# Residual tiles fetched and biased earlier in an attention block, and the next image's statistics moved by two turns

### What is the reference?

```python
xf = x.reshape(B, L, C)                       # 16, 1024, 512
qkv = group_norm(xf, gamma, beta) @ w_qkv + b_qkv
q, k, v = jnp.split(qkv, 3, axis=-1)
q, k, v = (heads(q) * factor, heads(k) * factor, heads(v))
scores = jnp.einsum('bhqd,bhkd->bhqk', q, k)
attn = jax.nn.softmax(scores, axis=-1)
out = jnp.einsum('bhqk,bhkd->bhqd', attn, v)
out = out.transpose(0, 2, 1, 3).reshape(B, L, C)
h = out @ w_out + b_out
return (xf + h).reshape(B, H, W, C)
```

### What was edited?

For each output tile at turn w, the fetch of the residual tile moves from turn w - 1 to w - 3, and the bias addition, now a job of its own, from w to w - 2. The loads and transposes of the next image and its statistics come two turns earlier, up to the variance; the scale and the normalization come one turn earlier, so that the scale falls in the turn after the variance and no longer in the same.

```diff
         for tt in range(TT):
-            put(at - 30 + tt if b else -30, "x_load", b, tt)
-            put(at - 28 + tt, "x", b, tt)
+            put(at - 32 + tt if b else -32, "x_load", b, tt)
+            put(at - 30 + tt, "x", b, tt)
             put(at - 14 + tt + 4 * (tt // 4) if b else tt - 7, "v", b, tt)
             w = at + IMAGE_TURNS + 2 + tt + 4 * (tt // 4)
             if b == BATCH - 1:
                 w = at + IMAGE_TURNS + tt
-            put(w - 1, "residual", b, tt)
+            put(w - 3, "residual", b, tt)
+            put(w - 2, "res_bias", b, tt)
             put(w, "out", b, tt)
             put(w + 1, "store", b, tt)
         for ct in range(CT):
-            put(at - 24 + ct // 2, "statistics", b, ct, 0)
-            put(at - 20 + ct // 2, "statistics", b, ct, 1)
-            put(at - 16 + ct // 2, "normalize", b, ct)
-        put(at - 18, "group_mean", b)
-        put(at - 17, "group_var", b)
-        put(at - 17, "scale", b)
+            put(at - 26 + ct // 2, "statistics", b, ct, 0)
+            put(at - 22 + ct // 2, "statistics", b, ct, 1)
+            put(at - 17 + ct // 2, "normalize", b, ct)
+        put(at - 20, "group_mean", b)
+        put(at - 19, "group_var", b)
+        put(at - 18, "scale", b)
...
-                elif kind == "out":
+                elif kind == "res_bias":
                     n = out_no(job[1], job[2])
                     if n == 0:
                         wait_taken(pool, ("bias",))
```

### What does the profiler show before the change?

The page is one execution under the profiler, slowest core; times in us unless marked ns, Lnnn a source line. Parts: engine busy times, 40 slices in busy tenths (PEclk is TensorE's granted clock), DMA queues, the critical chain, the costliest instruction groups (busy, mean ns, idle before and its releaser), DMA issues. The chain is left out here.

```text
span 4339.4 us, 52395 instructions
## 1 busy us (share of the span) xinstructions
PE 4133.1 (95%) x17480; PEld 1914.3 (44%) x17480; DVE 2887.7 (67%) x4039; ACT 2184.1 (50%) x2881; POOL 2453.6 (57%) x1178
## 2 busy tenths in 40 slices
PE   7899999999999999999999999999999999999998
PEld 3444444444444444444444444444444444444443
DVE  3766667666666666766667666676666667666665
ACT  2555554555555454554545545555454554545543
POOL 0655555555555555555555555555555555555556
PEclk9999999999999999999999999999999999999999
DMA  1102112121111201102111020211202112021111
GB/s 66 47 23 71 40 44 60 28 74 33 47 57 33 72 30 54 55 28 76 30 57 50 25 80 29 60 44 39 72 23 64 45 43 64 28 69 37 40 50 62
DMA packets 170597, 211.32 MB, mean 49 GB/s; under 512 B 87008, under 2 KB 87008, under 8 KB 170336
## 3 DMA queue, kind: packets, MB, share of 16 engines
q1 hardware_dynamic: 169184, 203.77, 15.8%
q10 hardware_dynamic: 1152, 4.19, 0.2%
HBM read 172.76 MB, written 35.13 MB: 48 GB/s over the span
## 5 line engine op out<-in xcount | busy, mean ns | idle before, releaser
L786 POOL TENSOR_TENSOR key_sum<-key_sum,prob 128x1024 f32<-128x1024 f32 x768 | 1817.3, 2366 | 1303.7 <-ACT prob L558 1246.8
L660 DVE TENSOR_REDUCE mx<-tops 128x1 f32<-128x512 f32 x1024 | 702.5, 686 | 1129.7 <-PE tops L437 1129.5
L558 ACT ACTIVATE prob<-prob 128x1024 f32<-128x1024 f32 x1024 | 1081.3, 1056 | 622.2 <-DVE prob L650 621.2
L650 DVE TENSOR_TENSOR prob<-scores,shift 128x1024 f32<-128x1024 f32 x1024 | 1243.8, 1215 | 7.8 <-POOL key_sum L786 3.8
L450 PE MATMUL pv<-prob,v 128*64 128x512 f32 x4096 | 998.1, 608 | 1.7 <-ACT prob L558 1.7
L564 ACT ACTIVATE tops<-tops 128x512 f32<-128x512 f32 x1024 | 611.3, 597 | 745.0 <-PE tops L437 735.9
L519 PE MATMUL item<-xn,wqkv 128*128 128x512 f32 x2016 | 928.5, 603 | 1.4 <-ACT v L605 1.4
L667 DVE TENSOR_REDUCE mx<-tops 128x1 f32<-128x512 f32 x1024 | 649.7, 676 | 0.0
L783 POOL TENSOR_TENSOR key_sum<-prob 128x1024 f32<-128x1024 f32 x128 | 302.1, 2360 | 526.0 <-ACT prob L558 526.0
L519 PEld LDWEIGHTS item<-xn,wqkv 128*128 128x128 f32 x2016 | 364.1, 191 | 499.6 <-issue 496.5
L519 PE MATMUL item<-wout,o 128*128 128x512 f32 x1032 | 496.9, 626 | 17.8 <-DVE res L744 7.6
(11 more groups left out here) (60 smaller groups left out, 2083.5 us busy)
## 6 DMA issues: line engine op xcount, KB each, us to landing
shift<-shift_dram SPq DMA_DIRECT2D x128, 512.0 KB, 4.0
res<-in_x SPq DMA_DIRECT2D x134, 256.0 KB, 3.0
rec<-rec_dram SPq DMA_DIRECT2D x256, 128.0 KB, 2.9
out<-res SPq DMA_DIRECT2D x128, 256.0 KB, 2.0
xt<-in_x SPq DMA_DIRECT2D x122, 256.0 KB, 2.7
wqkv<-in_w_qkv ACTq DMA_DIRECT2D x4, 768.0 KB, 8.8
shift_dram<-mrow SPq DMA_DIRECT2D x128, 4.0 KB, 2.1
den_dram<-den SPq DMA_DIRECT2D x128, 4.0 KB
```

The lines of the kernel that those rows point to most:

```text
L558: act.activation(prob[:, s % NP, :], prob[:, s % NP, :], ACT.Exp, scale=SCALE).then_inc(s_exp, 1)
L650: dve.tensor_tensor(prob[:, s % NP, :], scores[:, s % 2, :, :].rearrange("p e q -> p (e q)"), shift[:, j % 2, :], ALU.subtract).then_inc(s ...
L660: dve.tensor_reduce(mx[:, j % 2, 0, t, kh:kh + 1], tops[:, 0, :], AX_X, ALU.max).then_inc(s_top_0, 1)
L786: pool.tensor_tensor(total, total, prob[:, s % NP, :], ALU.add).then_inc(s_sum, 1)
```

### How long did it take before?

| | |
|---|---|
| median of 3 runs | 4347.19 us (4338.05 to 4349.9) |
| the profiled execution's own time | 4341.16 us |
| its span | 4339.4 us |
| TensorE busy | 4133.1 us, 95% |
| VectorE busy | 2887.7 us, 67% |
| GpSimd busy | 2453.6 us, 57% |
| ScalarE busy | 2184.1 us, 50% |
| mean granted clock of TensorE | 0.991 |

### What happened to the run time?

The changed kernel takes 4163.95 us (median of 4 runs, 4163.38 to 4166.82), beside 4342.8 us for the kernel before in 4 runs (4338.05 to 4349.9).

The account below looks back on a forecast made before the run. TensorE, busy 95% of the span, was taken to set the pace, so only its idle counted: about 130 us off, 4 us back in the tail, -126 us or 4221 us; predicted 4222 us, range 4195 to 4270.

Parts of the forecast that it names:

- About 130 of 138 us of TensorE's visible idle go: From 365 to 4290 us, TensorE's 138.2 us of idle behind VectorE's maximum was to shrink by about 130 us.
- the three places counted: TensorE's visible idle from 365 to 4290 us, all waits for VectorE's maximum: 62.9 + 43.4 + 31.9 = 138.2 us.
- The work on every engine stays the same: Whole kernel: the change only moves jobs between turns, so no engine's work changes; no time was entered for it.
- the forecast gain of 126 us: Whole kernel: about 130 us of TensorE idle removed, 4 us given back in the tail, so -126 us.
- The scale one turn later finds the inverse deviation done: Next image's statistics: scale one turn after the variance, ending VectorE's 57.1 us of waiting, 14 times 4.1 us each.
- The shared turns of transposes and projection cause no stall: Four turns per image still shared; no such stall seen in q or k item turns with VectorE work as long.
- The tail gives back 4 us: At the end: two bias additions, 2.49 us together, hold the first projection; the last divide is held too; 4 us.
- The 1 to 2 us for the last divide: In the tail: its transfers queue behind fetches that wait for stores, holding it an estimated 1 to 2 us.
- The feared loss, shift rows delayed behind the earlier fetches: Ordered queue: two blocks per image start over 4 us late, 32 x 4.1 = 131 us and more; slower, chance 0.02.
- The 4365 us named for that case: Whole kernel's time if earlier fetches delayed the shift rows and the gain was lost: about 4365 us.

### Why was the prediction right in direction and too small?

**The main cause.** GpSimd's bias addition to the residual tile came late, behind the key sums of its turn. VectorE, which works in order, waited for it, and then emptied a bank of PSUM too late for TensorE: the maxima bank, which the row maxima of the scores share with the next image's transposes. With the residual fetch and the bias addition moved alone, the kernel takes 4212.4 us beside 4340.1: 128 of the 179 us. The statistics part alone gives 52 us (4287.9), and the two add up.

**"About 130 of 138 us of TensorE's visible idle go": right.** TensorE's idle over the span fell by 134.5 us, from 206.3 to 71.8; in the steady stretch, from 365 us to the last image's tail, its waits for the maxima went from 138 us at the three places counted to 10.4.

**"The work on every engine stays the same", so the idle is the whole gain: this step failed.** The instructions stayed the same, their time did not: TensorE's busy time fell by 42.6 us, which the sum put at nothing. That is most of the 53 us between the forecast gain of 126 us and the measured 179. (Another 8.5 us are idle: 134.5 us fell, where the forecast had 126 after the tail; 6.8 us of it were waits before the group means, which the 138 us left out.)

Most of the 42.6 us is the clock. Behind a long wait TensorE mostly ran at the lower clock level for a while: in the kernel before, a wait of 3.18 us was followed by 3.94 us at a mean granted clock of 0.53 to 0.61, and the projection of an output tile took 4.92 us instead of 3.70. Two runs with the same extra work on VectorE, in one piece or in two halves per image, show it apart: TensorE's idle was 122.1 and 120.8 us, but with one wait of 3.45 us per image the busy time was 27.2 us higher than with two of 1.6 to 1.7 us, and the kernel 29.4 us slower. Over the whole kernel the mean clock rose from 0.991 to 0.998 with the change; an estimate from these, (1 - 0.991) x 4339 - (1 - 0.998) x 4162, makes 31 of the 42.6 us.

The rest goes with the number of waits. With the statistics part alone the mean clock was 0.998 too, yet TensorE waited 117 times in the steady stretch instead of 20, and its busy time was 21.4 us above that of the changed kernel (4111.9 against 4090.5): about 0.2 us per wait at most. The kernel before had 91 such waits, 71 more than the changed one, so up to some 15 us. This share is an estimate; what a wait costs apart from the clock was not isolated. The slow projection stood in the trace that the prediction was made from, right behind the very transpose whose 3.18 us of idle it quotes.

The Trainium skill, "TensorE: Matmul & The Clock Gate", section "What's actually happening", says that the throttled state is the default and that activity releases it, at one of two rates; the 0.50 after the 3.45 us wait and the 1.00 after the 1.68 us one agree with two rates.

**"The scale one turn later finds the inverse deviation done": true, but the wait that it removes was not the price.** The wait did vanish. But with the scale put back into the variance's turn, VectorE waited 47.7 us again and the kernel took only 11 us more (4175.3). With mean, variance, scale and normalization back in their old turns, and all else as changed, it took 4212.9 us, 49 us more, at 57.0 us of waiting. In the old turn GpSimd divides the attention output right behind the inverse deviation, the scale's multiplication of 128 x 4 elements on VectorE takes 1.22 us instead of 0.16, and the inverse deviation itself starts 0.66 us later after the variance; the maximum that TensorE needs came 3.28 us late instead of 1.22. Which of these weighs most was read from two timelines, not tried apart, and the scale one turn later with the rest in its old place was not tried either.

**"The shared turns of transposes and projection cause no stall": right.** TensorE has no wait at the transposes left in the steady stretch.

**"The tail gives back 4 us": right in mechanism, and near in size.** From the start of the last matmul on the probabilities to the end, the tail grew from 49.4 us (4290.03 to 4339.4) to 52.2 (4110.07 to 4162.3), 2.9 us. The first projection's wait for the divide grew from 7.36 to 9.62 us and that for the last divide from 0.78 to 2.16 us, as forecast; the first projection itself took 5.42 us instead of 6.16, which the sum did not have. The 1 to 2 us for the last divide were given without the rows behind them; the trace after shows 1.4.

**The feared loss, shift rows delayed behind the earlier fetches, did not come:** one wait of 2.3 us at the last block, nothing elsewhere. The 4365 us named for that case do not follow from the sum given with it: 131 us on top of the forecast 4221 make 4352.

### What carries over to other kernels?

When an idle time of TensorE is removed, look at the granted clock and the length of the matmuls right behind the wait, and add what they lose: here one wait of 3.45 us per image cost 29 us more over the kernel than two of half that length. A wait on an in-order engine that is not the bottleneck is not itself a cost: price it by how late the bank or tile reaches the engine that sets the pace, which differs from turn to turn (47.7 us of waiting cost 11 us in one turn; in another 57 us, with a slowed multiplication behind them, cost 49). Moving an addition that only needs loaded data a few turns ahead of its use took the in-order wait away here at no cost in work: GpSimd was busy 2456.1 us, beside 2453.6.

### What did the runs show of the hardware?

A tiny VectorE instruction with both inputs in SBUF can take as long as GpSimd's instruction beside it. In the changed kernel the offset's subtraction on 128 x 4 elements takes 2.29 us in a regular image, and 0.16 us in the first, where GpSimd has no key sums yet. The timeline around one of them:

```profile
1729.79 4.89 POOL L787 TENSOR_TENSOR key_sum<-key_sum,prob 128x1024 f32<-128x1024 f32 x2 [2.87 <-ACT prob L559]
...
1732.20 0.16 DVE L715 TENSOR_TENSOR moff<-grp,mul 128x4 f32<-128x4 f32 x1
1732.40 2.29 DVE L717 TENSOR_TENSOR off<-beta_c,moff 128x4 f32<-128x4 f32 x1
...
1735.42 0.62 PE L438 MATMUL tops<-k_hi,q_hi 64*128 64x512 f32 x2 [0.54 <-DVE mx L661]
```

The subtraction ends at 1734.69 us, and GpSimd's second sum at 1734.68. The same holds for the multiplication of the run with the residual part alone, which took 1.22 us and ended at 1762.60 us, with GpSimd's division, 1762.58. The Trainium skill, "SBUF — State Buffer", section "SBUF: two separate sides", says that VectorE instructions with two SBUF inputs and GpSimd instructions that read SBUF share a pair of ports as an exclusive lock, held for the whole instruction; these ends agree. VectorE's busy time rose by 38 us with the change, mostly by such small instructions: the 16 subtractions of the offset take 34.5 us instead of 2.6 and the 16 that make the deviations 31.7 instead of 8.2, while the 16 multiplications fell from 18.5 to 10.9. It did almost no harm: TensorE stood idle for 0.54 us before the last row shown.

The clock does not go by the length of one wait alone. In the kernel before, a projection behind a wait of only 1.86 us, with the sum of a denominator in between, was slow in two images (timeline, then a stretch: its length, busy time and instructions of PE, PEld, DVE, ACT and POOL, the granted clock, DMA share, GB/s):

```profile
991.48 1.08 PE L467 MATMUL tops<-key_sum,ones 128*64 128x512 f32 x4 [1.86 <-DVE mx L660]
992.49 5.40 PE L519 MATMUL item<-wout,o 128*128 128x512 f32 x8
```

```profile
993.50:996.00 2.50, 2.50 (x4) 0.99 (x3) 2.37 (x9) 0.64 (x2) 2.36 (x2) 0.51 0.01 2
```

In twelve other images the projection behind the same wait of 1.86 us took 3.70 us. The other way round, behind the wait of 3.18 to 3.21 us at the transposes the projection took 4.91 to 5.30 us in twelve of fourteen images, but 3.60 us in two:

```profile
646.29 0.66 PE L481 MATMUL tops<-ident,xt 128*128 128x128 f32 x4 [3.21 <-DVE mx L660]
646.78 3.60 PE L519 MATMUL item<-wout,o 128*128 128x512 f32 x8
```

What decides between the two was not tried.
